# Layer 1's routed batches in blocks of eight, four and two in place of blocks of four

**Profiler page.** How to read it: one execution, slowest core, us unless ns; L and a number is a source line. 1 busy time by engine, 2 the same in 40 slices (tenths; PEclk the granted TensorE clock), 3 DMA queues, 4 the chain that set the end, 5 groups by cost and what they waited for, 6 DMA issues and landing times. The chain is left out here.

```text
span 1296.7 us, 34122 instructions
## 1 busy us (share of the span) xinstructions
PE 1264.9 (98%) x11428; PEld 1250.9 (96%) x11428; DVE 1009.0 (78%) x1437; ACT 794.6 (61%) x1241; POOL 448.0 (35%) x622
## 2 busy tenths in 40 slices
PE   7999999999999999999999999999998999999898
PEld 6999999999999999999999999999998999999787
DVE  7778888777777777787777777777776898888575
ACT  3566666666665666666666666666565877777353
POOL 5434224200033223332233223332332466666222
PEclk9999999999999999999999999999999999999899
DMA  5121111100455555555555555555554355553022
GB/s 158 44 99 34 42 56 32 44 4 0 171 181 184 187 179 192 176 188 178 186 183 180 191 175 192 178 186 181 183 186 148 124 179 178 168 187 122 22 51 66
DMA packets 44428, 175.60 MB, mean 135 GB/s; under 512 B 7008, under 2 KB 15456, under 8 KB 44384
## 3 DMA queue, kind: packets, MB, share of 16 engines
q1 hardware_dynamic: 44384, 175.02, 40.3%
HBM read 166.60 MB, written 4.19 MB: 132 GB/s over the span
## 5 line engine op out<-in xcount | busy, mean ns | idle before, releaser
L601 PE MATMUL bank<-xg,whl 128*128 128x256 f32 x1568 | 443.4, 283 | 2.6 <-POOL xg L784 1.9
L602 PE MATMUL bank<-xg,whl 128*128 128x256 f32 x1568 | 441.3, 281 | 0.0
L603 PE MATMUL bank<-xg,whl 128*128 128x256 f32 x1568 | 441.0, 281 | 0.0
L942 ACT ACTIVATE whl<-raw 128x1024 fp32r<-128x1024 f32 x257 | 272.4, 1060 | 192.6 <-PE bank L603 191.4
L1017 DVE TENSOR_TENSOR whl<-raw,whl 128x1024 fp32r<-128x1024 f32 x257 | 322.3, 1254 | 86.8 <-ACT whl L942 86.1
L601 PE MATMUL bank<-ahl,whl 128*128 128x256 f32 x1072 | 303.4, 283 | 5.4 <-DVE ahl L1085 2.9
L603 PE MATMUL bank<-ahl,whl 128*128 128x256 f32 x1072 | 303.1, 283 | 0.0
L602 PE MATMUL bank<-ahl,whl 128*128 128x256 f32 x1072 | 302.5, 282 | 0.0
L601 PEld LDWEIGHTS bank<-xg,whl 128*128 128x128 f32 x1568 | 296.1, 189 | 5.0 <-issue 4.8
L602 PEld LDWEIGHTS bank<-xg,whl 128*128 128x128 f32 x1568 | 295.7, 189 | 0.0
L603 PEld LDWEIGHTS bank<-xg,whl 128*128 128x128 f32 x1568 | 295.1, 188 | 0.0
(11 more groups left out here) (129 smaller groups left out, 1694.2 us busy)
## 6 DMA issues: line engine op xcount, KB each, us to landing
raw<-in_w SPq DMA_DIRECT2D x200, 768.0 KB, 4.3
acc<-in_x SPq DMA_DIRECT2D x8, 512.0 KB, 3.6
parts<-stage SPq DMA_DIRECT2D x96, 32.0 KB, 1.8
out<-gel SPq DMA_DIRECT2D x24, 128.0 KB, 2.4
stage<-in_weight SPq DMA_DIRECT2D x8, 256.0 KB, 2.9
stage<-in_mask SPq DMA_DIRECT2D x8, 256.0 KB, 3.1
parts<-last SPq DMA_DIRECT2D x32, 32.0 KB, 1.8
out<-parts SPq DMA_DIRECT2D x8, 128.0 KB, 2.4
```

What stands on the lines that cost most here:

```text
L601: mm(out, w_lo, x_hi, start=start, stop=False, **kw)
L602: mm(out, w_hi, x_lo, start=False, stop=False, **kw)
L603: return mm(out, w_hi, x_hi, start=False, stop=stop, **kw)
L942: se.activation(whl[:, p, 0, 0:GU], raw[:, s % RAWS, 0:GU], ACT.Copy).then_inc(s_whi, 1)
```

**Old kernel.**

| what | value |
|---|---|
| median time | 1297.83 us |
| the profiled execution's span | 1296.7 us |
| TensorE matmul busy | 1264.9 us (98%), 11428 matmul records |
| VectorE busy | 1009.0 us (78%) |
| ScalarE busy | 794.6 us (61%) |
| GpSimd busy | 448.0 us (35%) |
| DMA | 175.60 MB, mean 135 GB/s |
| mean granted TensorE clock | 0.994 |

**Reference program.**

```python
x = x + L0(x, cond)          # base matrix plus LoRA experts
x = x + L1(x, cond)          # below
x = x + L2(x, cond)          # one of eight experts per batch
x = x + L3(x, cond)          # masked matrices mixed per batch

def _gemma_mlp(x, gate_w, up_w, down_w):        # 256 -> 1024 -> 256
    g = jnp.einsum('bsh,hi->bsi', x, gate_w)
    u = jnp.einsum('bsh,hi->bsi', x, up_w)
    return jnp.einsum('bsi,ih->bsh', jax.nn.gelu(g, approximate=True) * u, down_w)

def L1(x, router_logits):
    w, sel = top_k(softmax(router_logits), 2)
    w = w / w.sum(axis=-1, keepdims=True)
    out = sum over the experts e of w[b, e] * _gemma_mlp(x, skill_gate[e], skill_up[e], skill_down[e])
    return out + _gemma_mlp(x, shared_gate, shared_up, shared_down)
```

**Modification.** Layer 1 is done in three sizes. The fixed table has 8 shared and 9 routed blocks of eight batches (`N_WIDE` 17), 16 pairs of batches, and 8 blocks of four: 136 routed slots in place of 152. A new function `wide` runs the eight-batch blocks with 512 moving columns, with one bank each for gate, up and activation. From the second block on, each step of a block also carries one step of a pair: there the activations are the stationary operand and the weights move, so the hidden activation is transposed on TensorE before its down product, and a pair's result is transposed back once. Shared blocks are now gathered and added through the slot table too, with weight 1. The four-batch blocks follow in the old function without its shared part. Layer 0's routing table gets three levels. Layer 3's parts are written to DRAM during `wide` and read back during the four-batch blocks, since `parts` takes its place on chip only after `wide`.

```diff
+EIGHT, PAIR = 8, 2
+N_SHARED = NB // EIGHT
+N_EIGHT = (2 * NB - NE * (EIGHT - 1)) // EIGHT
+N_FOUR = (2 * NB - NE * (BLK - 1)) // BLK - N_EIGHT * (EIGHT // BLK)
+N_PAIR = (2 * NB + NE * (PAIR - 1)) // PAIR - (N_EIGHT * EIGHT + N_FOUR * BLK) // PAIR
-N_SHARED = NB // BLK
-N_TOP2 = (2 * NB + NE * (BLK - 1)) // BLK
...
-            layer0(nc, sem, mem, banks, d, s_raw, ahead)
-            mlp(nc, sem, mem, banks, d, 1, s_raw, ahead)
+                layer0(nc, sem, mem, banks, d, s_raw, ahead)
+                wide(nc, sem, mem, banks, d, s_raw, ahead, parts_of)
+            mem["parts"] = into(whole)("parts", [P, COL3], BF16)
...
+            mlp(nc, sem, mem, banks, d, 1, s_raw, ahead, parts_of)
...
-ROUTED = 22
-N_ROUTE = ROUTED + 13
-N_TABLE = 14
+ROUTED = 32
+N_ROUTE = ROUTED + 16
+N_TABLE = 24
...
+def wide(nc, sem, mem, banks, d, s_raws, ahead, parts_of):
...
+    ps_gate, ps_up, act1, ps_out = banks[0], banks[1], banks[2], banks[3:5]
+    ps_r, ps_t, ps_or = banks[5], banks[6], banks[7]
...
+            # on GpSimd
+            gather(0, 0)
+            gather(1, 1)
+            gather_pair(0, 0)
+            def body(b, u):
...
+                if not last:
+                    gather(b + 1, 1 - u)
+                add_block(b - 1)
+                if not last:
+                    gather_pair(b, u)
+                if not known(b, 1):
+                    add_pair(b - 2, added2(b - 2))
+                mask_and_split(b - 1)
...
+            # on TensorE
+            def project(b, s, c, u):
...
+                for o, bank, freed, done in ((0, ps_gate, s_gel, s_gate), (CH, ps_up, s_act, s_up)):
+                    wait(pe, freed, t)
+                    for k in range(KD):
+                        q = o + k * STEPH + c * P
+                        m = split3(mm, bank[:, :], whl[:, p, 0, q:q + P], whl[:, p, 1, q:q + P],
+                                   xg8[u][:, k, :], xg8[u][:, KD + k, :], start=k == 0, stop=k == KD - 1)
+                    m.then_inc(done, 1)
...
+            def pair_project(j, s, u):
...
+                for k in range(KD):
...
+                    m = split3(mm, ps_r[:, :].rearrange("p (a i) -> p a i", a=2),
+                               xr[:, u, k, :], xr[:, u, KD + k, :], w[0], w[1],
+                               start=k == 0, stop=k == KD - 1)
...
+            def pair_turn(q):
...
+                for c in range(2):
+                    m = nc.tensor.transpose(ps_t[:, c * P:(c + 1) * P], actr[:, c * P:(c + 1) * P], ident[:, :])
...
+            def body(b, u):
+                paired = not known(b, 0)
+                j = b - 1
+                for s in range(n_st):
+                    behind = paired and not (known(b, 1) and s == 0)
+                    js = (j, s - 1) if s else (j - 1, n_st - 1)
+                    project(b, s, 0, u)
+                    if behind:
+                        pair_turn(js[0] * n_st + js[1])
+                    if s == 1 and paired and not known(b, 1):
+                        pair_back(b - 2)
+                    if s:
+                        down(b, s - 1, 1)
+                    elif not known(b, 0):
+                        down(b - 1, n_st - 1, 1)
+                    project(b, s, 1, u)
+                    if behind:
+                        pair_down(*js)
+                    down(b, s, 0)
+                    if paired:
+                        pair_project(j, s, 1 - u)
...
+            # on VectorE, one step
+                    if behind:
+                        pair_act(q - 1)
+                    if paired:
+                        pair_w_lo(j, s)
+                    act(t)
...
+                    act_lo(t, 0)
+                    if behind:
+                        pair_lo(q - 1)
+                    if s == 0 and not known(b, 0):
+                        output(b - 1)
...
+                    act(t + 1)
+                    act_lo(t + 1, 1)
+                    if paired:
+                        pair_d_lo(j, s)
```

More of the change, by code:

```diff
@@ L40 @@
 RAWS = 4
-N_SHARED = NB // BLK
-N_TOP2 = (2 * NB + NE * (BLK - 1)) // BLK
+EIGHT, PAIR = 8, 2
[3 more added lines that the diff above has]
+N_PAIR = (2 * NB + NE * (PAIR - 1)) // PAIR - (N_EIGHT * EIGHT + N_FOUR * BLK) // PAIR
+ROUTED1 = N_EIGHT * EIGHT + N_FOUR * BLK + N_PAIR * PAIR
+SLOT4 = NB + N_EIGHT * EIGHT
+SLOT2 = SLOT4 + N_FOUR * BLK
+SLOTS1 = NB + ROUTED1
+N_WIDE = N_SHARED + N_EIGHT
+N_EBLK1 = N_WIDE + N_FOUR + N_PAIR
+LEVELS = 3
 N_TOP1 = (NB + NE * (BLK - 1)) // BLK
-SLOTS1, SLOTS2 = N_TOP2 * BLK, N_TOP1 * BLK
-assert N_SHARED % 2 == 0 and N_TOP2 % 2 == 0 and N_TOP1 % 2 == 0
+SLOTS2 = N_TOP1 * BLK
+assert N_WIDE == N_PAIR + 1 and N_WIDE % 2 == 1 and N_FOUR % 2 == 0 and N_TOP1 % 2 == 0
 assert I1 == 4 * STEPH and H2 == 2 * STEPH
 assert RAWS == I1 // STEPH
+WT = EIGHT * TOK
+PT = PAIR * TOK
+GU = 2 * CH
 R_LORA = 16
@@ L66 @@
 PIECE_STEPS = 5
-PIECE_DMAS = (P // ROWP) * QUARTERS
+PARTS = 3
+PART_OF_KIND = (0, 1, 2, 2)
 def wait(eng, sem, value):
@@ L108, in build @@
         banks = [whole.enter_context(nc.psum_tensor(f"bank{i}", [P, CH], F32)) for i in range(8)]
-        s_raw = {layer: [sem(f"s_raw{r}_{layer}") for r in range(RAWS)] for layer in (1, 2)}
+        parts_of = nc.dram_tensor("w3_parts", (N_STAGE, PARTS, P, STAGE), BF16, kind="Internal").ap()
+        s_raw = {key: [sem(f"s_raw{r}_{key}") for r in range(RAWS)] for key in ("wide", 1, 2)}
         ahead = {name: sem(f"s_{name}") for name in
[L115 to L119, removed]
+                 ("whi", "wlo", "dhi", "dlo", "whi1", "wlo1", "dhi1", "dlo1",
+                  "whi2", "wlo2", "dhi2", "dlo2", "b0", "b", "placed")}
+        with ExitStack() as moe:
+            sb = into(moe, "right")
             mem.update(
@@ L135, in build @@
                 bslot2=sb("bslot2", [1, SLOTS2], I32),
-                eblk1=sb("eblk1", [1, N_TOP2], I32),
+                eblk1=sb("eblk1", [1, N_EBLK1], I32),
                 eblk2=sb("eblk2", [1, N_TOP1], I32),
             )
-            layer0(nc, sem, mem, banks, d, s_raw, ahead)
-            mlp(nc, sem, mem, banks, d, 1, s_raw, ahead)
-            mlp(nc, sem, mem, banks, d, 2, s_raw, ahead)
+            with ExitStack() as phase:
+                sb = into(phase)
+                stage = sb("stage", [P, 2, STAGE])
+                mem.update(
+                    y=sb("y", [P, KD * WT]),
+                    xg8=[xg[:, :, :, :].rearrange("p u c t -> p (u c t)")
+                         .rearrange("p (c t) -> p c t", c=2 * KD),
+                         sb("xg_odd", [P, 2 * KD, WT], F32R)[:, :, :]],
+                    xr=sb("xr", [P, 2, 2 * KD, PT], F32R),
+                    whlr=sb("whlr", [P, 2, WCOL], F32R),
+                    gelr=sb("gelr", [P, STEPH]),
+                    actr=sb("actr", [P, STEPH]),
+                    ahlr=sb("ahlr", [P, 2, STEPH], F32R),
+                    yr=sb("yr", [P, D]),
+                    y2=sb("y2", [P, KD * PT]),
+                    wtok=sb("wtok", [P, N_PAIR]),
+                    ident=sb("ident", [P, P]),
+                    stage=stage,
+                    zero=sb("zero", [P, 1]),
+                    piece=[sb("last", [P, STAGE], BF16)[:, :], stage[:, 1, STAGE // 2:].bitcast(BF16),
+                           stage[:, 1, 0:STAGE // 2].bitcast(BF16)],
+                )
+                layer0(nc, sem, mem, banks, d, s_raw, ahead)
+                wide(nc, sem, mem, banks, d, s_raw, ahead, parts_of)
+            mem["parts"] = into(whole)("parts", [P, COL3], BF16)
+            sb = into(moe, "right")
+            mem.update(y=sb("y_b", [P, CH]), xa=sb("xa", [P, CH])[:, :], btab=sb("btab", [P, NBIAS])[:, :])
+            mlp(nc, sem, mem, banks, d, 1, s_raw, ahead, parts_of)
+            mlp(nc, sem, mem, banks, d, 2, s_raw, ahead, parts_of)
         with ExitStack() as phase:
@@ L200, in layer0 @@
     iota_b = rb(NB, P)
[L201 to L204, removed]
+    iota_s = rb(NB, ROUTED1)
+    ident = mem["ident"][:, :]
+    icnt = rb(P, 4, NE, dt=I32)
+    fcnt = rb(P, 4, NE)
+    run = rb(P, 3, 2 * LEVELS * NE).rearrange("p r (a e) -> p r a e", a=2)
+    first = rb(P, 2, LEVELS * NE)
+    late = rb(NB, 2, NE)
+    shift = rb(NB, 2, NE)
     rank = rb(NB, 2, NE)
@@ L207, in layer0 @@
     hpos = rb(NB, 3, NE)
-    onehot = rb(NB, 2 * SLOTS1 + SLOTS2)
+    onehot = rb(NB, 2 * ROUTED1 + SLOTS2)
     wb = rb(NB, 2, P)
-    iota4 = rb(1, N_TOP2)
-    ended = rb(1, N_TOP2, NE)
-    n_ended = rb(1, N_TOP2)
+    n_routed = N_EBLK1 - N_SHARED
+    starts1 = rb(1, n_routed)
+    starts2 = rb(1, N_TOP1)
+    ended = rb(1, n_routed * LEVELS * NE)
+    n_ended = rb(1, n_routed)
     yrep = rb(P, NB)
@@ L265, in _ @@
             for r in range(2):
[L266 to L272, removed]
+                load_step(sp, mem, d["w1"], s_raw["wide"], NE, r, r)
         @block.gpsimd
@@ L277, in _ @@
             pool.memset(ones, 1.0).then_inc(s_const, 1)
+            pool.memset(ident, 0.0).then_inc(s_const, 1)
```

(168 more changed lines are left out.)

424 lines of the change are left out of this document (379 added, 45 removed).

**Effect.** Faster: a run takes 1.7% less time than it did.

The kernel after takes 1275.95 us (median of four runs, 1272.21 to 1278.77) against 1297.62 us before in the same comparison: ratio 0.9832, 95% interval 0.9814 to 0.9849, 21.7 us less. The forecast was 49 us less.

The account below looks back on a forecast made before the run. The prediction took TensorE to bound layer 1: 924 us before, 847 after, 77 less. Giving back 5, about 11, about 4 and 8 us left net 49 us saved: 1248 us, 1222 to 1285 in 8 of 10 cases.

Parts of the forecast that it names:

- the list of what is given back: Losses set against 77 us saved: first gather 5 us, drain about 11, longer routing table about 4, held output 8.
- the first gather: Layer 1's start: the first wide block waits for eight gathers of 0.65 us, 5 us lost.
- the drain: Between wide part and four-batch blocks: pipe empties over eight adds, the pair's way out and four gathers, about 11 us.
- the longer table: The longer routing table was to add about 4 us.
- a held output: The output in each block's first step may hold TensorE half a microsecond, 8 us in all.
- The price of a 512-column matmul: Layer 1's wide steps: 226 ns per 512-column matmul, with 12 ns belonging to the stationary tile; a wide step 8.14 us.
- The paired steps: Layer 1: wide step plus a pair's twelve matmuls and two transposes, 10.5 us each; 64 of them 672 us.
- the pairs' way back: Layer 1: transposing the pairs' results back was to take 5 us in all.
- The unpaired first block: Layer 1's first eight-batch block, which carries no pair, was to take 33 us.
- The transposes: Two float32 transposes on TensorE per paired step, taken at 0.15 us, with 0.33 us about the most.
- The way to the other side: Paired steps: shared in-order queues and single banks make TensorE wait 1.2 us each, giving 1318 us; chance of slower 0.09.

**Why the prediction was right in direction and wrong in size.**

The change made the kernel 21.7 us faster (1297.62 to 1275.95 us), as forecast in sign; the forecast was 49 us. The main cause of the gain is less padding in layer 1, that is fewer slots that no batch fills. The table has 136 routed slots in place of 152, with the 64 shared batches 200 batches of work in place of 216, 7.4% fewer columns, and what lets it shrink is the pairs: with the pairs left out and their batches put into blocks of four the kernel took 1325.49 us, 49.5 us more and slower than before the change. The 512-column matmul adds little: with each of them in the eight-batch blocks cut in two the time rose by 7.8 us only. The largest part of the shortfall, 18.0 of some 27 us, is a transfer that the forecast put at nothing, the first item below.

The account, from the traces, of how 61 us saved became 21: layer 1 had 216 steps of 4.28 us, 924.5 us; after, the eight-batch part runs from 80.83 to 806.7 us, 725.9, and 32 steps of 4.28 us are 137.0 more, 862.9 in all and 61.6 less. To that come 8.6 us (layer 0 ends later), 6.0 (longer idle time ahead of the first block), 10.5 (drain between the parts) and 15.4 (wait behind the read-back), 40.5 together, which leaves 21.1. The profiled spans differ by 22.5.

- **The step that failed: the list of what is given back lacked the read-back of layer 3's parts.** It had the first gather, the drain, the longer table and a held output, and no term, nor a reason for leaving it out, for the 4 MB that now come from DRAM during the blocks of four. They are issued in one burst ahead of the next weights; the transfer engines are 98% busy for 21.9 us, the weights arrive late, and TensorE stands for 15.4 us. With the same sixteen transfers spread behind the weight loads, one each, the kernel took 1257.9 us, 18.0 us less. With that the change is worth 40.5 us (1298.43 before in that comparison), near the forecast. The Trainium skill, on the page "DMA: Bandwidth & Descriptors", section "Issuing engines are not separate DMA queues", says that transfers started by ScalarE, SyncE or GpSimd run on the same 16 DMA engines and interleave. No run here shows it, as SyncE starts every transfer; whether issuing the burst from another engine would help was not tried.
- **The price of a 512-column matmul was too low.** The prediction took 12 ns per matmul as fixed and belonging to the stationary tile, from layer 3's 113 ns with 64 stationary columns, and came to 226 ns. Measured are 234 ns in the projection and 232 in the down product, nearly twice the 117 to 119 ns of 256 columns. Nor are the 12 ns a fixed price per matmul: at a granted clock of 0.50 the trace has 0.213 us for 256 columns and 0.426 for 512, with 128 stationary columns as well. Half of these would be 107 and 213 ns, and what comes on top at full clock is 10 to 12 ns for 256 columns and 19 to 21 for 512, so it grows with the columns. The paired steps take 10.73 us each, 10 us over the forecast in all (64 steps forecast at 10.5 us and 5 us for the pairs' way back; measured 687 us). The unpaired first block, whose first 6 us ran at a granted clock of 0.50, and the last pair's way out, with two waits of 0.9 and 1.1 us, add 6.
- **The longer table was too cheap.** The estimate was 4 us; layer 0's last matmul ends 8.6 us later. TensorE's first wait ahead of a low-rank product is 3.0 us in place of 0.75, the wait for the table's product 2.8 in place of 1.1. Behind them the whole chain is longer: VectorE hands its counts to GpSimd at 14.13 us in place of 12.17, GpSimd's running sums and shifts take 7.8 us in place of 4.8, and VectorE's block table behind them 4.3 in place of 2.3, as one operation on 792 elements of one partition takes about 1 us and there are three of them. These are some 7 us; and from 39.0 to 42.5 us TensorE runs at a granted clock of 0.51, where the kernel before had 1.00, and falls another 1 us or so behind.
- **Right:** the first gather (5 us forecast, 6.0 measured) and the drain (11 forecast, 10.5 measured). The transposes were put at 0.15 us each, as a guess below a bound of 0.33, and took 0.115.
- **Too dear:** the output in a block's first step was to hold TensorE for 8 us in all, and it held it for none; TensorE is busy for all of the 625 us looked at. That these 8 us cancelled half of the 16 missed on the steps is luck.
- **The way to the other side did not come.** Pair and block were to wait for each other in ScalarE's and VectorE's in-order queues for 1.2 us per step. VectorE is busy for 436.68 of those 625 us, 70%, and no step waits.

**What to carry to other kernels.**

When a change moves a tensor off the chip and back, put the way back into the sum as a transfer that stands in line with all others: ask which load is next in that queue, when it is needed, and how long the transfers ahead of it keep the engines full. Spread such bytes behind the loads that have slack. And count the seams: a new stage with its own buffers brought a gather, a drain and stretches at half clock here, 16.5 us of idle time, and 40.5 with the longer table and the read-back, against 61.6 saved. So the wider block paid here only together with the padding that it let the kernel leave out.

**What was not expected of the hardware.**

- In a burst of sixteen 256 KB transfers SyncE needed 1.3 us per issue (20.8 us for sixteen); with a weight load between them 0.42 us. The shortest issue of the burst took 0.43 us and the longest 4.40, with the transfer engines 98% busy at 211 GB/s, so the price seems to be their draining and not the issuing. Spread, weights and parts together moved at 246 GB/s with no wait.
- A 512-column float32 matmul with a new 128-column stationary tile costs 228 to 234 ns, and two of 256 columns 235: nearly a price per column. At a granted clock of 0.50 the same matmul costs 426 ns; why it isn't half of that, 213 ns, at 1.00 stays open, as no run here takes it apart.
- A float32 transpose of 128 by 128 costs 115 ns within the stream of matmuls.
- After the 15.4 us wait the granted clock was 0.50 (1.2 GHz) from 866 to 872 us, and matmuls of 256 columns started 0.21 us apart in place of 0.12; the same is seen behind the 8.7 and 10.5 us seams, where the granted clock from 80.8 to 88 us is 0.58 and from 817.2 to 821.2 us 0.56. The Trainium skill says on the page "TensorE: Matmul & The Clock Gate", Part 1, that the half rate is the default state and activity releases it; the trace agrees, with 0.50 behind the wait.
